# Second norm of a two-layer block: first sums on GpSimd, the last product one half later, the last block stored in three parts on two queues

## The chip, the cores and the metric

One Trainium2 chip, one program on 8 cores. Even cores run role a, odd cores role b (a branch on the core's number at the start). The metric is the device time of the slowest core in microseconds (us).

## What is computed

The reference, cut to its frame: an attention-like layer with its output projection, a norm, a mixture of eight low-rank products gated by a softmax, and a second norm.

```python
x = _layernorm(x + _L0_attn_ref(x, Wq, Wk, Wv, Wg, Ws, Wo, g_norm_weight), axis=-1)
x = _layernorm(x + _L0_ffn_ref(x, U, V, W1, b1, W2, b2), axis=-1)
...
def _layernorm(x, axis=-1, eps=1e-5):
    m = jnp.mean(x, axis=axis, keepdims=True)
    v = jnp.var(x, axis=axis, keepdims=True)
    return (x - m) / jnp.sqrt(v + eps)
...
    h = jax.nn.relu(jnp.einsum('bsd,de->bse', x, W1) + b1)
    alpha = jax.nn.softmax(jnp.einsum('bse,ek->bsk', h, W2) + b2, axis=-1)
    vx = jnp.einsum('krd,bsd->bskr', V, x)
    uvx = jnp.einsum('kdr,bskr->bskd', U, vx)
    out = jnp.einsum('bsk,bskd->bsd', alpha, uvx)
```

The input is 4 sequences of 2048 tokens with 2048 features. Matmuls take bf16 and sum in f32; norms are in f32.

## The kernel before

Each sequence goes to two cores. Role a takes its first 1152 tokens (9 blocks of 128), role b the last 896 (7 blocks). The program is a hand-written order of instructions for each engine; `Prog.wait` and `Prog.inc` put the semaphores between them, and an engine runs its own list strictly in order.

The part in question is the last one, from line 1159 on. For each block c of 128 tokens, the block's 2048 output features come in two halves of 1024 (h2 = 0 and 1):

- `u_pair` (L1184) runs 8 matmuls on TensorE into two PSUM banks that lie side by side (tiles `no`, `aw` or `p` in turn; in the last stretch three pairs of banks rotate).
- `u_part` (L1167) is one VectorE instruction on that half, a scalar_tensor_tensor (L1172): x1 = x1 * rstd + PSUM, with the sum of the result written to a column of `us`. ScalarE then squares the half (L294) and writes the sum of the squares to a column of `uq`. The mean of the first norm, `nb1`, isn't added to x1 but carried along as one number a token.
- `ln2` (L1207) turns the sums of both halves into mean, variance and reciprocal root. On VectorE, all on one column of 128 numbers: `e0` (square sum of the first half plus epsilon), `mu` (both sums, times 1/D), `d` (mu + nb1) and `nv` (d*d - e0). On ScalarE: Ln, then Exp, which gives 1/sqrt. Then again on VectorE: `nb` (-mu * rstd), with a scalar_tensor_tensor. Then two products of 1024 columns on GpSimd (`norm`, L1227, L1233) and two stores of 512 KB each from SyncE's queue (`ydma`, L305), on the semaphores OD0 and OD1.
- Of the last block the second half is done as two quarters of 512 columns (`split`), `ln2_early` (L1200) adds up what is known between them, and the two products are one of 1280 columns on VectorE and one of 768 on ScalarE, each with its own store from SyncE's queue.

`u_step` (L1273) sets the order: it issues `u_pair`, and after the first half of a block it runs the `ln2` of the block before, whole:

```python
        if h2 == 0 and behind:
            behind.pop(0)()
        if h2 == 1:
            behind.append(lambda: ln2(c, split))
```

Blocks 0 to 5 of role a are interleaved with other matmuls (L1281 to L1302); blocks 6, 7 and 8 come one after the other at the very end (L1322). So VectorE's list there is: half (6,0), ln2(5), half (6,1), half (7,0), ln2(6), half (7,1), half (8,0), ln2(7), two quarters of (8,1), ln2(8).

Of the kernel before, what the change touches and what calls it, by code (L numbers as in the profile page):

```python
# [15 lines left out]
D = 2048  # L16
# [123 lines left out]
def emit(nc, sh, role):  # L140
# [1043 lines left out]
    def u_pair(c, h2, npair, split=False):  # L1184

        two, parts = pairs[turn[0] % npair]
        turn[0] += 1
        ms = [u_bank(c, 2 * h2 + i, bank) for i, bank in enumerate(parts)]
        if split:
            u_part(c, 1, 1024, 512, parts[0][:, :], [ms[0]])  # L1190
            ln2_early(c)
            u_part(c, 2, 1536, 512, parts[1][:, :], [ms[1]])
        else:
            t = u_part(c, h2, h2 * 1024, 1024, two[:, 0:1024], [ms[1]])
            for bank in parts:
                set_free(bank, t)

    early = {}

    def ln2_early(c):  # L1200

        u, q = us[c % 3], uq[c % 3]
        e0 = v_ts1(q.ap(4, 1), q.ap(0, 1), eps_ap, ALU.add, [sums[(c, 0)][1]])
        s0 = v_tt(u.ap(4, 1), u.ap(0, 1), u.ap(1, 1), ALU.add, [sums[(c, 0)][0], sums[(c, 1)][0]])
        early[c] = (s0, e0)

    def ln2(c, split):  # L1207
# [4 lines left out]
        a1, q1 = sums[(c, last_)]  # L1212
        if split:
            a0, e0 = early[c]
        else:
            a0, q0 = sums[(c, 0)]
            e0 = v_ts1(q.ap(4, 1), q.ap(0, 1), eps_ap, ALU.add, [q0])
        mu = v_ts(u.ap(5, 1), u.ap(4 if split else 0, 1), u.ap(last_, 1), 1.0 / D, ALU.add, ALU.mult, [a0, a1])
        d = v_ts1(u.ap(6, 1), u.ap(5, 1), nb1.ap(c, 1), ALU.add, [mu])
        if split:  # L1220
            e0 = v_tt(q.ap(4, 1), q.ap(4, 1), q.ap(1, 1), ALU.add, [e0, sums[(c, 1)][1]])
        nv = v_stt(q.ap(5, 1), u.ap(6, 1), u.ap(6, 1), q.ap(4, 1), ALU.mult, ALU.subtract, [d, e0])
        l = s_act(m.ap(2, 1), q.ap(5, 1), AF.Ln, bias=q.ap(last_, 1), scale=-1.0, waits=[nv, q1])
        r = s_act(m.ap(3, 1), m.ap(2, 1), AF.Exp, scale=-0.5, waits=[l])
        nb = v_stt(u.ap(7, 1), u.ap(5, 1), -1.0, m.ap(3, 1), ALU.mult, ALU.mult, [r])

        def norm(eng, lo, n, sem):  # L1227
# [6 lines left out]
            ydma(yout[c * 128:c * 128 + 128, lo:lo + n], xs, sem, [o])  # L1234
            return o

        if split:
            norm("v", 0, 1280, "OD0")
            norm("s", 1280, 768, "OD1")
# [33 lines left out]
    def u_step(npair, split=False):  # L1273
        _, c, h2 = todo.pop(0)
        u_pair(c, h2, npair, split)
        if h2 == 0 and behind:
# [214 lines left out]
```

How the kernel before makes its waits and increments, by code:

```python
    def wait(self, eng, toks):  # L47
        for tok in toks:
            if tok is None:
                continue
            sem, n = tok
            if n <= 0 or self.seen[eng].get(sem, 0) >= n:
                continue
            self.seen[eng][sem] = n
            h = self.h[sem]
            self.streams[eng].append(lambda e, h=h, n=n: e.wait_ge(h, n))
# [4 lines left out]
    def inc(self, eng, sem, fn, dn=1):  # L61
        self.n[sem] += dn
        h = self.h[sem]
        self.streams[eng].append(lambda e, fn=fn, h=h, dn=dn: fn(e).then_inc(h, dn))
        return (sem, self.n[sem])
```

## Time and profile before

| what | value |
|---|---|
| median of 3 runs | 878.39 us (877.83 to 879.69) |
| the profiled execution: its time | 880.18 us |
| its span, slowest core (core 4, role a) | 878.6 us |
| spans of the 8 cores | 858.5 to 878.6 us |
| busy share: PE, DVE, ACT, POOL | 96%, 41%, 39%, 17% |
| granted TensorE clock, core 4 | 0.993 |
| moved by DMA | 77.45 MB, 88 GB/s |

The span runs from the first to the last instruction of a core; the run's time is longer by what lies around it (880.18 against 878.6). The profile's page shows the slowest core. In the 40 slices of 22 us of the page PE stands at 9 tenths or more in all but the first and the last, which has 3:

```
PE   3999999999999999999999999999999999999993
DVE  1121254545555545464545555464553000022244
ACT  0211255654656455555555654101222222223334
POOL 6000012221222112122121222001112000001223
```

In the rows further below, PE is TensorE, DVE VectorE, ACT ScalarE, POOL GpSimd and SPq SyncE's queue. A row of the timeline gives start, duration, engine, line, operation, output <- inputs, and in brackets how long the engine had been idle before and who released it.

### The profile page before, as it was taken

What the parts mean: (1) busy time and instruction counts of PE and PEld (TensorE: products, weight loads), DVE (VectorE), ACT (ScalarE), POOL (GpSimd) and SP (SyncE); (2) the same over time, 40 slices, a digit from 0 to 9 for tenths busy, and PEclk for the clock granted to TensorE, in tenths of its full rate; (3) what the DMA queues carried; (4) which work ended last, traced back from release to release, by engine and by line L of the source; (5) the groups of instructions that cost most, each with busy time, mean ns of one, the idle gap of its engine ahead of it and who ended that gap; (6) DMA issues with size and microseconds to landing.
All of it is one profiled execution on the core that took longest, in us unless ns stands there. A gap on an engine that the chain in (4) does not pass through costs nothing.

```text
span 878.6 us, 15119 instructions; the slowest of 8 cores (858.5 to 878.6 us)
## 1 busy us (share of the span) xinstructions
PE 842.3 (96%) x5521; PEld 454.6 (52%) x5585; DVE 363.4 (41%) x862; ACT 343.9 (39%) x747; POOL 149.1 (17%) x195
## 2 busy tenths in 40 slices
PE   3999999999999999999999999999999999999993
PEld 1444555555555555555555554444445666655551
DVE  1121254545555545464545555464553000022244
ACT  0211255654656455555555654101222222223334
POOL 6000012221222112122121222001112000001223
PEclk9999999999999999999999999999999999999997
DMA  8999802240522235222450117937903900006224
GB/s 149 172 169 171 147 1 49 50 94 3 97 49 49 45 54 97 49 43 38 114 97 1 36 69 166 285 118 112 176 0 60 215 15 1 1 1 144 97 97 195
DMA packets 13616, 77.45 MB, mean 88 GB/s; under 512 B 1632, under 2 KB 1632, under 8 KB 6624
## 3 DMA queue, kind: packets, MB, share of 16 engines
q0 software_dynamic: 9504, 57.51, 36.4%
q1 hardware_dynamic: 4032, 18.90, 5.5%
q8 instruction: 47, 0.77, 0.4%
q14 instruction: 33, 0.27, 0.1%
HBM read 124.47 MB, written 9.44 MB: 152 GB/s over the span
## 4 chain that ended last, share of the span: by engine, by line
PE 90%; DMA 5%; issue 2%; POOL 1%; DVE 1%; ACT 1%; POOLq 0%; DVEq 0%; ACTq 0%
PE p L247 64%; PE no L247 18%; DMA ws_a<-wsp 5%; PE tb L247 4%; PE aw L247 3%; PE st L247 1%; POOL xfm_a L301 1%; POOL ws_a L301 0%; ACT sqd_a L294 0%; DVE x_a L1172 0%; ACT mv_a L291 0%; POOLq L1388 0%; ACT x_a L291 0%; DVE bst_a L1008 0%; DVE x_a L267 0%
## 5 line engine op out<-in xcount | busy, mean ns | idle before, releaser
L247 PE MATMUL p<-s_a,xfm_a 128*128 128x512 bf16 x1117 | 253.0, 379 | 1.8
L247 PEld LDWEIGHTS p<-s_a,xfm_a 128*128 128x128 bf16 x1152 | 111.2, 98 | 123.9
L555 POOL TENSOR_TENSOR ng_a<-ng_a,gt_a 128x512 f32<-128x512 f32 x36 | 45.7, 1271 | 300.1 <-ACT gt_a L291 244.7
L247 PE MATMUL p<-x2fm_a,s_a 128*128 128x384 bf16 x512 | 87.5, 326 | 0.0
L267 DVE TENSOR_TENSOR awm_a<-aw,cbs 128x1024 bf16<-128x1024 f32 (+1 forms) x38 | 44.4, 1168 | 99.7 <-PE aw L247 99.7
L247 PE MATMUL p<-s_a,ofm_a 128*128 128x512 bf16 x325 | 74.6, 379 | 0.6
L247 PE MATMUL p<-xfm_a,wq_a 128*128 128x384 bf16 x384 | 66.2, 326 | 0.0
L247 PEld LDWEIGHTS p<-x2fm_a,s_a 128*128 128x128 bf16 x512 | 48.4, 97 | 32.1 <-issue 0.6
L247 PE MATMUL p<-xfm_a,wk_a 128*128 128x384 bf16 x384 | 64.4, 326 | 0.0
L247 PE MATMUL no<-s_a,ofm_a 128*128 128x512 bf16 x235 | 54.1, 379 | 0.3
L247 PEld LDWEIGHTS p<-s_a,ofm_a 128*128 128x128 bf16 x336 | 32.1, 98 | 36.1
L247 PEld LDWEIGHTS p<-xfm_a,wk_a 128*128 128x128 bf16 x384 | 37.1, 98 | 23.4
L297 ACT COPY ke_a<-tb 128x512 bf16<-128x512 bf16 x36 | 21.1, 585 | 69.6 <-PE tb L247 69.5
L247 PEld LDWEIGHTS p<-xfm_a,wq_a 128*128 128x128 bf16 x384 | 36.6, 98 | 22.1
L291 ACT ACTIVATE gt_a<-gt_a 128x512 f32<-128x512 f32 x72 | 45.3, 630 | 6.9 <-ACT gt_a L291 0.4
L247 PE MATMUL no<-x2fm_a,s_a 128*128 128x384 bf16 x256 | 43.6, 325 | 0.0
L585 POOL TENSOR_SCALAR dg_a<-cbs,psf_a 128x128 bf16<-128x128 bf16 x64 | 37.9, 601 | 26.2 <-DVE s1bd_a L279 26.1
L247 PE MATMUL p<-ws_a,xfm_a 128*128 128x512 bf16 x109 | 27.3, 397 | 15.3 <-DMA ws_a<-wsp 15.2
L276 DVE SCALAR_TENSOR_TENSOR ot_a<-no,rs_a,ng_a 128x128 bf16<-128x128 f32 x144 | 40.3, 342 | 0.3 <-ACT rs_a L291 0.3
L291 ACT ACTIVATE gt_a<-ng_a 128x512 f32<-128x512 f32 x36 | 22.7, 630 | 40.4 <-DVE ng_a L270 38.8
L291 ACT ACTIVATE hT_a<-p,cfs 128x384 bf16<-128x384 f32 x32 | 18.5, 578 | 47.6 <-PE st L247 42.4
L247 PEld LDWEIGHTS no<-s_a,ofm_a 128*128 128x128 bf16 x240 | 23.2, 98 | 26.4
(150 smaller groups left out, 1090.1 us busy)
## 6 DMA issues: line engine op xcount, KB each, us to landing
s_a<-w1p POOLq DMA_DIRECT2D x10, 1024.0 KB, 14.5
x_a<-x_main SPq DMA_DIRECT2D x9, 1024.0 KB, 13.0
s_a<-wvp POOLq DMA_DIRECT2D x8, 1024.0 KB, 18.6
s_a<-wgp POOLq DMA_DIRECT2D x8, 1024.0 KB, 12.0
s_a<-wop POOLq DMA_DIRECT2D x8, 1024.0 KB, 13.1
y<-x_a SPq DMA_DIRECT2D x16, 512.0 KB, 2.8
xfm_a<-xt_main POOLq DMA_DIRECT2D x12, 384.0 KB, 23.1
ws_a<-wsp POOLq DMA_DIRECT2D x8, 512.0 KB, 27.3
```

The lines of the kernel that those rows point to most:

```text
L247: return t.matmul(out, lhsT, rhs, start=start, stop=stop, is_transpose=tp, skip_group_check=skip)
L267: return vop(lambda v: v.tensor_tensor(out, a, b, op), waits)
L276: return vop(lambda v: v.scalar_tensor_tensor(out, a, s, b, op0, op1), waits)
L291: return sop(lambda s: s.activation(out, a, func, bias=bias, scale=scale), waits)
L297: return sop(lambda s: s.copy(out, a), waits)
L301: return P.inc("gpsimd", sem, lambda g: g.dma_start(out=out, in_=in_), 16)
L555: g_tok[it] = gop(lambda e: e.tensor_tensor(b, b, gt.ap(0, 512), ALU.mult), [sg, n])
L585: d = gop(lambda e, p=p: e.tensor_scalar(dg[b].ap(p * 128, 128), ident, pf[p], None, ALU.mult), [tp, t_cb, np_mm.get(it - 2)])
```

## The change

- `ln2_first` (new) does a block's first sums on GpSimd, right after its first half: `p0` = -sum/D - nb1 and `e0`, two one-column tensor_scalar operations. The scratch columns `u.ap(4)` and `q.ap(4)` hold them.
- `ln2` is left with two one-column operations on VectorE, `nd` (the negated shifted mean) and `nv`, both as tensor_scalar, where the second operand of each is given as a per-partition scalar. `mu` and `d` as such are gone; in the last block the sum with `uq` is a tensor_scalar too.
- `ln2_rows` (new) is the rest: `nb`, now a tensor_scalar, the products and the stores. `u_step` now takes one piece off `behind` at every step, so `ln2(c)` comes behind half (c+1,0) as before, and `ln2_rows(c)` behind half (c+1,1). For block 7 it is issued between the two quarters of (8,1).
- The last block goes out in three parts: 768 and 768 columns by VectorE, 512 by ScalarE; the first two from SyncE's queue, the third from ScalarE's (`sdma`, new).

```diff
--- before.py
+++ after.py
@@ -299,6 +299,10 @@
     def gdma(out, in_, sem, waits=()):
         P.wait("gpsimd", waits)
         return P.inc("gpsimd", sem, lambda g: g.dma_start(out=out, in_=in_), 16)
+
+    def sdma(out, in_, sem, waits=()):
+        P.wait("scalar", waits)
+        return P.inc("scalar", sem, lambda g: g.dma_start(out=out, in_=in_), 16)
 
     def ydma(out, in_, sem, waits=()):
         P.wait("sync", waits)
@@ -1188,21 +1192,34 @@
         ms = [u_bank(c, 2 * h2 + i, bank) for i, bank in enumerate(parts)]
         if split:
             u_part(c, 1, 1024, 512, parts[0][:, :], [ms[0]])
-            ln2_early(c)
+            ln2_second(c)
+            behind.pop(0)()
             u_part(c, 2, 1536, 512, parts[1][:, :], [ms[1]])
         else:
             t = u_part(c, h2, h2 * 1024, 1024, two[:, 0:1024], [ms[1]])
+            if h2 == 0:
+                ln2_first(c)
             for bank in parts:
                 set_free(bank, t)
 
-    early = {}
-
-    def ln2_early(c):
+    firsts = {}
+
+    def ln2_first(c):
 
         u, q = us[c % 3], uq[c % 3]
-        e0 = v_ts1(q.ap(4, 1), q.ap(0, 1), eps_ap, ALU.add, [sums[(c, 0)][1]])
-        s0 = v_tt(u.ap(4, 1), u.ap(0, 1), u.ap(1, 1), ALU.add, [sums[(c, 0)][0], sums[(c, 1)][0]])
-        early[c] = (s0, e0)
+        a0, q0 = sums[(c, 0)]
+        p0 = gop(lambda e: e.tensor_scalar(u.ap(4, 1), u.ap(0, 1), -1.0 / D, nb1.ap(c, 1), ALU.mult, ALU.subtract),
+                 [a0, *ln_tok[c], *s_used.get(c % 3, [])])
+        e0 = gop(lambda e: e.tensor_scalar(q.ap(4, 1), q.ap(0, 1), eps_ap, None, ALU.add),
+                 [q0, *s_used.get(c % 3, [])])
+        firsts[c] = (p0, e0)
+
+    def ln2_second(c):
+
+        u = us[c % 3]
+        p0, e0 = firsts[c]
+        p1 = v_ts(u.ap(4, 1), u.ap(1, 1), -1.0 / D, u.ap(4, 1), ALU.mult, ALU.add, [p0, sums[(c, 1)][0]])
+        firsts[c] = (p1, e0)
 
     def ln2(c, split):
 
@@ -1210,19 +1227,22 @@
         m, u, q = mv[c], us[b], uq[b]
         last_ = 2 if split else 1
         a1, q1 = sums[(c, last_)]
+        p0, e0 = firsts[c]
+        nd = v_ts(u.ap(5, 1), u.ap(last_, 1), -1.0 / D, u.ap(4, 1), ALU.mult, ALU.add, [a1, p0])
         if split:
-            a0, e0 = early[c]
-        else:
-            a0, q0 = sums[(c, 0)]
-            e0 = v_ts1(q.ap(4, 1), q.ap(0, 1), eps_ap, ALU.add, [q0])
-        mu = v_ts(u.ap(5, 1), u.ap(4 if split else 0, 1), u.ap(last_, 1), 1.0 / D, ALU.add, ALU.mult, [a0, a1])
-        d = v_ts1(u.ap(6, 1), u.ap(5, 1), nb1.ap(c, 1), ALU.add, [mu])
-        if split:
-            e0 = v_tt(q.ap(4, 1), q.ap(4, 1), q.ap(1, 1), ALU.add, [e0, sums[(c, 1)][1]])
-        nv = v_stt(q.ap(5, 1), u.ap(6, 1), u.ap(6, 1), q.ap(4, 1), ALU.mult, ALU.subtract, [d, e0])
+            e0 = v_ts1(q.ap(4, 1), q.ap(4, 1), q.ap(1, 1), ALU.add, [e0, sums[(c, 1)][1]])
+        nv = v_ts(q.ap(5, 1), u.ap(5, 1), u.ap(5, 1), q.ap(4, 1), ALU.mult, ALU.subtract, [nd, e0])
         l = s_act(m.ap(2, 1), q.ap(5, 1), AF.Ln, bias=q.ap(last_, 1), scale=-1.0, waits=[nv, q1])
         r = s_act(m.ap(3, 1), m.ap(2, 1), AF.Exp, scale=-0.5, waits=[l])
-        nb = v_stt(u.ap(7, 1), u.ap(5, 1), -1.0, m.ap(3, 1), ALU.mult, ALU.mult, [r])
+        if split:
+            ln2_rows(c, split, nd, l, r)
+        else:
+            behind.append(lambda: ln2_rows(c, split, nd, l, r))
+
+    def ln2_rows(c, split, nd, l, r):
+        b = c % 3
+        m, u = mv[c], us[b]
+        nb = v_ts(u.ap(7, 1), u.ap(5, 1), nb1.ap(c, 1), m.ap(3, 1), ALU.add, ALU.mult, [nd, r])
 
         def norm(eng, lo, n, sem):
             xs = x1[c].ap(lo, n)
@@ -1231,12 +1251,13 @@
             else:
                 o = (vop if eng == "v" else gop)(
                     lambda e: e.tensor_scalar(xs, xs, m.ap(3, 1), u.ap(7, 1), ALU.mult, ALU.add), [nb, r])
-            ydma(yout[c * 128:c * 128 + 128, lo:lo + n], xs, sem, [o])
+            (sdma if eng == "s" else ydma)(yout[c * 128:c * 128 + 128, lo:lo + n], xs, sem, [o])
             return o
 
         if split:
-            norm("v", 0, 1280, "OD0")
-            norm("s", 1280, 768, "OD1")
+            norm("v", 0, 768, "OD0")
+            norm("s", 1536, 512, "OD1")
+            norm("v", 768, 768, "OD0")
         else:
             norm("g", 0, 1024, "OD0")
             s_used[b] = [norm("g", 1024, 1024, "OD1"), l]
@@ -1273,7 +1294,7 @@
     def u_step(npair, split=False):
         _, c, h2 = todo.pop(0)
         u_pair(c, h2, npair, split)
-        if h2 == 0 and behind:
+        if behind:
             behind.pop(0)()
         if h2 == 1:
             behind.append(lambda: ln2(c, split))
```

VectorE, role a, from half (7,0) to half (7,1) and the `nb` of block 6. `x_a,us_a<-x_a,rst_a,p` is a half; `mv_a` holds what ScalarE gives. Before:

```order
L1172 SCALAR_TENSOR_TENSOR x_a,us_a<-x_a,rst_a,p 128x1024 [waits MM,GP]
L273 TENSOR_SCALAR uq_a<-uq_a,cfs 128x1
L270 TENSOR_SCALAR us_a<-us_a 128x1 [waits VE]
L273 TENSOR_SCALAR us_a<-us_a,nb_a 128x1 [waits VE]
L276 SCALAR_TENSOR_TENSOR uq_a<-us_a,uq_a 128x1 [waits VE]
L276 SCALAR_TENSOR_TENSOR us_a<-us_a,mv_a 128x1 [waits SC]
L1172 SCALAR_TENSOR_TENSOR x_a,us_a<-x_a,rst_a,no 128x1024 [waits MM]
```

And now:

```order
L1176 SCALAR_TENSOR_TENSOR x_a,us_a<-x_a,rst_a,p 128x1024 [waits MM,GP]
L270 TENSOR_SCALAR us_a<-us_a 128x1 [waits VE,GP]
L270 TENSOR_SCALAR uq_a<-us_a,uq_a 128x1 [waits VE,GP]
L1176 SCALAR_TENSOR_TENSOR x_a,us_a<-x_a,rst_a,no 128x1024 [waits MM]
L270 TENSOR_SCALAR us_a<-us_a,nb_a,mv_a 128x1 [waits SC]
```

Two small operations have left VectorE, and the one that waits for ScalarE (`waits SC`) stands behind the next half instead of ahead of it.

VectorE, role a, the last block, from its first quarter of half 1 to the end. Before:

```order
L1172 SCALAR_TENSOR_TENSOR x_a,us_a<-x_a,rst_a,p 128x512 [waits MM]
L273 TENSOR_SCALAR uq_a<-uq_a,cfs 128x1
L267 TENSOR_TENSOR us_a<-us_a 128x1 [waits VE]
L1172 SCALAR_TENSOR_TENSOR x_a,us_a<-x_a,rst_a,p 128x512 [waits MM]
L270 TENSOR_SCALAR us_a<-us_a 128x1 [waits VE]
L273 TENSOR_SCALAR us_a<-us_a,nb_a 128x1 [waits VE]
L267 TENSOR_TENSOR uq_a<-uq_a 128x1 [waits SC]
L276 SCALAR_TENSOR_TENSOR uq_a<-us_a,uq_a 128x1 [waits VE]
L276 SCALAR_TENSOR_TENSOR us_a<-us_a,mv_a 128x1 [waits SC]
L1233 TENSOR_SCALAR x_a<-x_a,mv_a,us_a 128x1280 [waits VE]
```

And now:

```order
L1176 SCALAR_TENSOR_TENSOR x_a,us_a<-x_a,rst_a,p 128x512 [waits MM]
L270 TENSOR_SCALAR us_a<-us_a 128x1 [waits GP,VE]
L270 TENSOR_SCALAR us_a<-us_a,nb_a,mv_a 128x1 [waits SC]
L1176 SCALAR_TENSOR_TENSOR x_a,us_a<-x_a,rst_a,p 128x512 [waits MM]
L270 TENSOR_SCALAR us_a<-us_a 128x1 [waits VE]
L273 TENSOR_SCALAR uq_a<-uq_a 128x1 [waits GP,SC]
L270 TENSOR_SCALAR uq_a<-us_a,uq_a 128x1 [waits VE]
L270 TENSOR_SCALAR us_a<-us_a,nb_a,mv_a 128x1 [waits SC]
L1253 TENSOR_SCALAR x_a<-x_a,mv_a,us_a 128x768 [waits VE]
L1253 TENSOR_SCALAR x_a<-x_a,mv_a,us_a 128x768
```

Two waits stand ahead of the last quarter now: one for GpSimd's sum of this block, and block 7's `nb`, which waits for ScalarE.

GpSimd, role a, its last instructions: the products of block 6, the first sums of block 8, the products of block 7. Before, the list had the products alone; now:

```order
L1253 TENSOR_SCALAR x_a<-x_a,mv_a,us_a 128x1024 [waits VE,SC]
L1253 TENSOR_SCALAR x_a<-x_a,mv_a,us_a 128x1024
L1211 TENSOR_SCALAR us_a<-us_a,nb_a 128x1 [waits VE,GP]
L1213 TENSOR_SCALAR uq_a<-uq_a,cfs 128x1 [waits SC]
L1253 TENSOR_SCALAR x_a<-x_a,mv_a,us_a 128x1024 [waits VE,SC]
L1253 TENSOR_SCALAR x_a<-x_a,mv_a,us_a 128x1024
```

Block 8's sums stand behind both products of block 6.

## Rows read from the trace of the kernel before

**Rows 1.** Spans and granted clock of a core of role a and one of role b

```profile
core 4: 878.6 us, clock 0.993
core 5: 859.1 us, clock 0.981
```

**Rows 2.** Waits of VectorE, core 4, 853 to 879 us: total, times, longest

```profile
DVE us_a L276 <- ACT mv_a L291: 4.4, 4, 1.2
```

**Rows 3.** Timeline, core 4: TensorE's pairs of banks and the half behind the first

```profile
853.92 1.24 PE L247 MATMUL no<-ut_a,vx_a 128*128 128x512 bf16 x5 [0.23 <-DVE vx_a L267]
...
855.34 1.28 DVE L1172 SCALAR_TENSOR_TENSOR x_a<-x_a,rst_a,no 128x1024 f32<-128x1024 f32 x1 [1.56 <-PE no L247]
...
860.20 1.89 PE L247 MATMUL aw<-ut_a,vx_a 128*128 128x512 bf16 x8
...
861.93 1.89 PE L247 MATMUL p<-ut_a,vx_a 128*128 128x512 bf16 x8
```

**Rows 4.** Timeline, core 4: half (7,0), norm of block 6, half (7,1)

```profile
859.98 1.28 DVE L1172 SCALAR_TENSOR_TENSOR x_a<-x_a,rst_a,p 128x1024 f32<-128x1024 f32 x1
...
861.54 1.15 ACT L294 ACTIVATE sqd_a<-x_a,nbs_a 128x1024 bf16<-128x1024 f32 x1
...
863.37 0.16 DVE L276 SCALAR_TENSOR_TENSOR us_a<-us_a,mv_a 128x1 f32<-128x1 f32 x1 [1.22 <-ACT mv_a L291]
863.48 1.28 DVE L1172 SCALAR_TENSOR_TENSOR x_a<-x_a,rst_a,no 128x1024 f32<-128x1024 f32 x1
863.77 2.37 POOL L1233 TENSOR_SCALAR x_a<-x_a,mv_a,us_a 128x1024 f32<-128x1024 f32 x2 [2.34 <-DVE us_a L276]
```

**Rows 5.** Timeline, core 4: the last block, from block 7's nb on

```profile
868.08 0.16 DVE L276 SCALAR_TENSOR_TENSOR us_a<-us_a,mv_a 128x1 f32<-128x1 f32 x1 [1.21 <-ACT mv_a L291]
868.47 2.37 POOL L1233 TENSOR_SCALAR x_a<-x_a,mv_a,us_a 128x1024 f32<-128x1024 f32 x2 [2.34 <-DVE us_a L276]
868.53 0.75 DVE L1172 SCALAR_TENSOR_TENSOR x_a<-x_a,rst_a,p 128x512 f32<-128x512 f32 x1 [0.30 <-issue]
...
869.39 0.28 DVE L267 TENSOR_TENSOR us_a<-us_a 128x1 f32<-128x1 f32 x1
869.60 0.73 DVE L1172 SCALAR_TENSOR_TENSOR x_a<-x_a,rst_a,p 128x512 f32<-128x512 f32 x1
...
870.45 0.21 DVE L270 TENSOR_SCALAR us_a<-us_a 128x1 f32<-128x1 f32 x1
...
870.89 0.15 DVE L267 TENSOR_TENSOR uq_a<-uq_a 128x1 f32<-128x1 f32 x1
871.12 0.19 ACT L294 ACTIVATION_READ_ACCUMULATOR sqd_a<-x_a,nbs_a 128x1 f32 x1
871.15 0.22 DVE L276 SCALAR_TENSOR_TENSOR uq_a<-us_a,uq_a 128x1 f32<-128x1 f32 x1
871.52 0.29 ACT L291 ACTIVATE mv_a<-uq_a 128x1 f32<-128x1 f32 x1 [0.22 <-DVE uq_a L276]
...
872.49 0.95 DVE L1233 TENSOR_SCALAR x_a<-x_a,mv_a,us_a 128x1280 f32<-128x1280 f32 x1
```

**Rows 6.** The page's groups: GpSimd's shortest operation

```profile
L585 POOL TENSOR_SCALAR dg_a<-cbs,psf_a 128x128 bf16<-128x128 bf16 x64 | 37.9, 601 | 26.2 <-DVE s1bd_a L279 26.1
```

**Rows 7.** SyncE's queue: stores of block 7, then of block 8, from first issue on

```profile
869.74 1.51 SPq L305 DMA_DIRECT2D y<-x_a  x2
...
873.51 0.81 SPq L305 DMA_DIRECT2D y<-x_a  x2
```

**Rows 8.** Busy time by stretch, core 4 (from:to, length, PE, PEld, DVE, ACT, POOL, PEclk, DMA share, GB/s)

```profile
870.50:873.25 2.75, 0.00 (x0) 0.00 (x0) 1.58 (x6) 2.07 (x5) 0.34 (x1) 0.50 0.94 378
873.50:874.25 0.75, 0.00 (x0) 0.00 (x0) 0.00 (x0) 0.01 (x1) 0.00 (x0) 0.50 0.06 22
874.25:877.00 2.75, 0.00 (x0) 0.00 (x0) 0.00 (x0) 0.00 (x0) 0.00 (x0) 0.50 0.96 380
877.00:878.60 1.60, 0.00 (x0) 0.00 (x0) 0.00 (x0) 0.00 (x0) 0.00 (x0) 0.50 0.05 12
```

## The prediction

> **What bounds the kernel now.** I read the spans of the cores first, then the page's 40 slices, the waits of VectorE in the last 25 us, and the timeline of that stretch. The cores of role a set the time; role b ends almost 20 us earlier and may change as it likes [rows 1]. TensorE is busy nine tenths and more up to the last slice, so up to about 853 us this change can save nothing: whatever VectorE waits for there lies beside matmuls. What counts is the tail of blocks 6, 7 and 8. There TensorE makes one pair of banks each 1.73 us (860.20 to 861.93) and is done at 861.93 + 1.89 = 863.82 [rows 3]. VectorE takes the last pair only at 868.53 and 869.60 [rows 5]: it is 4.7 us late, and the end of the kernel hangs on VectorE's list, not on TensorE. The reason stands in the waits: four times it sat in front of `nb` for ScalarE's Exp, 4.4 us in all, 1.2 us at the longest [rows 2]. Three of the four have halves queued behind them. Behind VectorE's last product come the stores: the last megabyte flows from 874.25 to 877.00 at a DMA share of 0.96, and 1.60 us later the span ends [rows 8].
>
> **`nb` one half later.** I lay out the new tail from the rows. A half can begin 0.18 us after its pair of banks (855.34 against 853.92 + 1.24) [rows 3]. Half (8,0), on the pair `aw` of 860.20, can so begin at 860.20 + 1.89 + 0.18 = 862.27, half (7,0), two pairs before, at 858.81 instead of 859.98 [rows 3, 4]. Nothing is in VectorE's way: a half keeps it 1.2 us and what is left of the norm some 0.5 us (two operations of 0.21, one behind the other), less than the 1.73 us of a pair. So it follows TensorE up to (8,0). From the start of such a half to `nb` of the block before took 863.37 - 859.98 = 3.39 us, by way of the square on ScalarE that starts at 861.54, Ln and Exp [rows 4]; ScalarE's order isn't changed. `nb` of block 7 comes then at 862.27 + 3.39 = 865.66, and the last quarter, which the change puts right behind it, 0.11 us later (863.37 to 863.48 [rows 4]): 865.77, before 869.60.
>
> **First sums on GpSimd.** On VectorE this takes away two operations of about 0.2 us a block. On GpSimd it adds two a block, and of block 8 they stand behind block 6's products. By the same steps block 6's `nb` comes at 858.81 + 3.39 = 862.20, the products 0.40 us later for 2.37 us (863.37, 863.77 [rows 4]), up to 864.97. No row shows a one-column operation on GpSimd. The nearest is 601 ns for 128 columns [rows 6], the floor VectorE's 0.21 [rows 5]. I take 0.6, the nearest in engine and kind, and 0.2 for the way to VectorE (from 0 to the 0.40 of the way in the other direction): the sum is there at 865.77, and VectorE still has one operation to make of it and then `nb`. I put the last quarter at 865.9, that is **3.7 us earlier**. The ends: 0.45 us from `nb` to the quarter, as in the last block now (868.08 to 868.53 [rows 5]), and a late sum make it 3.2; ScalarE coming round to the square of (8,0) 0.2 us sooner makes it 3.9. In blocks 0 to 5 the added sums lie beside matmuls and one reload of weights that GpSimd's queue issues there; what covers the wait for that is the five matmul tiles and more between its issue (L1284) and its use, each of 16 matmuls.
>
> **Other forms of the small operations.** With two operands from SBUF, the sum in the last block took 0.28 us at 869.39, while GpSimd's product of 868.47 ran, and ended where that product did; the same kind of sum took 0.15 at 870.89, when GpSimd was done. A tensor_scalar beside GpSimd's second product, at 870.45, took its normal 0.21 [rows 5]. So the new form escapes a hold of at most 1.2 us (half of 2.37) and in this trace of 0.13. On this the Trainium skill, "SBUF — State Buffer", section "Who interferes with whom", says that VectorE and GpSimd share one pair of ports, held for a whole instruction by whoever starts first, and that VectorE needs it for two SBUF inputs and for its fast modes. The trace agrees for the two inputs; by that rule the sum would stay as it is here, but not for the products, see the third rival.
>
> **The end of block 8's norm.** From the last quarter to the products it took 872.49 - 869.60 = 2.89 us. One operation less in VectorE's part is worth little: Ln started at 871.52, and it also waits for the square's sum, which ScalarE read out from 871.12 to 871.31, while `nv` ran from 871.15 to 871.37 [rows 5]. I give it 0.1, and take 0.05 back for the `nb` of 0.21 instead of 0.16. Products at 865.9 + 2.84 = 868.74.
>
> **Three stores.** The product of 1280 columns took 0.95 us, the first store was issued 873.51 - 872.49 = 1.02 us after its start [rows 5, 7]. 768 columns take 0.57 (in proportion) to 0.65 (with the 0.21 of one column as a fixed part); I take 0.65, issue at 868.74 + 0.72 = 869.46, and 0.75 us from there to the first bytes as before (873.50 to 874.25, [rows 8]): 870.21. But block 7's bytes are still under way then. Its products began at 868.47, and its stores keep the DMA engines at 0.94 up to 873.25, 4.8 us after [rows 5, 8]. Now they begin at 865.66 + 0.40 = 866.06 and so fill the engines up to 870.84. Only then do block 8's bytes get through, 0.63 us later than they could. The bytes are as many as before, at a share of 0.96 a second queue moves no more in the same time, so 2.75 us, then 1.60 to the end: 870.84 + 2.75 + 1.60 = 875.2 us of span. The issue on ScalarE's queue costs ScalarE nothing that is waited for, since it has no work left.
>
> **The sum.** 3.7 + 0.05 from VectorE, 0.3 from the shorter first product, less 0.63 for block 7's bytes: **3.4 us less than 878.6**. The profiled execution lasted 880.18, 1.8 more than the median of the three runs, so I expect 876.8 for a like execution and 878.39 - 3.4 = **875.0 us** as median. A difference under 0.2% (1.76 us) can't be told from none.
>
> **The rivals.**
> 1. *The stores don't queue up.* If block 8's first bytes get in among block 7's, and the three parts fill gaps, the 0.63 us isn't lost, and 874.3 us comes out. For it: the three runs of stores stand at 0.94 to 0.96, a little room. Against: that room is 4% of 5.5 us. Chance 0.13.
> 2. *The first store on ScalarE's queue is dear.* No row has a store from ScalarE. If it lands 1.7 to 3.4 us after the others, it takes the gain back down to within 0.2%: about 877.3. Against: it carries 256 KB of 1 MB and is issued before VectorE's second part. Or TensorE's pace to 853 us differs by as much for other reasons. Chance 0.10.
> 3. *VectorE's last products are held by GpSimd.* They run faster than a column a ns (1280 in 0.95 us [rows 5]), GpSimd's second product of block 7 ends at 866.06 + 2.37 = 868.43, and they want to start at 868.74. If GpSimd comes 0.3 us later, they have to wait for it, up to 1.2 us, and block 7's last store is later too: 2.2 us of gain, 876.2 us. For it: the margin is thin, and block 8's second sum stands ahead of those products. The rule on the port pair named above would have it so (its fast modes); no row here shows it for a product. Chance 0.16.
> 4. *GpSimd becomes the bound, and the kernel slower.* Half (6,0) at 855.34 gives block 5's `nb` at 858.73, products to 861.50 [rows 3, 4]. Behind them come in one row: two sums, block 6's products, two sums, block 7's products. At a price d of one sum block 7's products begin at 861.50 + 2.37 + 4d, their bytes flow until 4.8 later, then 2.75 + 1.60: 873.0 + 4d. At d = 0.6 this is 875.4, level with my sum. The end is where it was at d = 1.4 us, and slower by 0.2% from 1.85 us on, three times the 601 ns of [rows 6]. At 2.0: 881.0 of span, 880.8 as median. A row for 128 columns speaks against it, though no row for this form speaks at all. Chance 0.05.
>
> **How the numbers follow.** My forecast has 0.56, with 874.4 to 875.6 for itself. With the rivals, faster has 0.56 + 0.13 + 0.16 = 0.85, within 0.2% 0.10, slower 0.05. The range must take in rivals 1 and 3 and the better part of 2, and leaves out the fourth: 873.9 to 876.9.
>
> **What the profile of the changed kernel would show.** The waits of VectorE for `mv_a` in the last 25 us fall from 4.4 to 1.5 us or less. The last quarter starts 2.1 us after TensorE's last matmul, where it was 5.8. GpSimd's one-column sums take 0.6 us or less. Block 7's bytes and block 8's leave no gap. Up to 853 us TensorE's times are unchanged. I am wrong if VectorE waits for GpSimd by more than half a us ahead of the last quarter, if the last products start later than 2.9 us behind it, or if the last store to land is ScalarE's by more than 1 us.

## The result, and the profile after

The changed kernel took 876.65 us (median of 11 runs) against 879.13 us for the kernel before in the same comparison: a ratio of 0.9974, 95% interval 0.9965 to 0.9983, which is 2.3 us less (the two medians differ by 2.5). One of the 11 runs took 1000.25 us with the cores of one die at a clock of 0.85 to 0.88; the ratio leaves it out. A second comparison of the same two kernels gave 0.9965 (0.9953 to 0.9977). Both lie clear of no change; the gain is two to three microseconds where 3.4 were forecast.

TensorE's end moves by a microsecond or two from core to core and from execution to execution (862.07 to 863.82 us on role a's cores before, 860.95 to 862.60 after, 862.08 to 863.50 in the second profile of the same changed kernel), which is as much as the effects in question. So from here on the tail is measured on each core from the end of its own last matmul. Before, the span ended 14.8 us after that; now 12.2 to 12.4.

The profile after shows core 2 as the slowest. The spans:

```profile
core 0: 873.4 us, clock 0.994
core 1: 857.4 us, clock 0.985
core 2: 875.0 us, clock 0.996
```

Role b is still far ahead. The waits of VectorE in the tail, which were the argument in [rows 2], read in the changed kernel:

```profile
DVE us_a L270 <- ACT mv_a L291: 1.4, 3, 0.8
DVE us_a L270 <- POOL us_a L1211: 0.6, 1, 0.6
DVE uq_a L270 <- POOL x_a L1253: 0.4, 2, 0.2
```

4.4 us of waiting for ScalarE have become 1.4, and 0.6 us of waiting for GpSimd is new. The third line isn't such a wait, though it names GpSimd: it stands at `nv`, 0.18 us behind VectorE's own `nd`, and the same 0.18 us is put down to `nd` where GpSimd has no product under way. The timeline of core 2, to be laid beside [rows 3] to [rows 5]:

```profile
860.71 1.89 PE L247 MATMUL p<-ut_a,vx_a 128*128 128x512 bf16 x8
...
863.83 0.30 POOL L1211 TENSOR_SCALAR us_a<-us_a,nb_a 128x1 f32<-128x1 f32 x1
864.11 0.29 POOL L1213 TENSOR_SCALAR uq_a<-uq_a,cfs 128x1 f32<-128x1 f32 x1
...
864.31 0.21 DVE L270 TENSOR_SCALAR us_a<-us_a 128x1 f32<-128x1 f32 x1 [0.63 <-POOL us_a L1211]
864.47 0.27 DVE L270 TENSOR_SCALAR us_a<-us_a,nb_a,mv_a 128x1 f32<-128x1 f32 x1
864.66 0.74 DVE L1176 SCALAR_TENSOR_TENSOR x_a<-x_a,rst_a,p 128x512 f32<-128x512 f32 x1
...
864.97 2.37 POOL L1253 TENSOR_SCALAR x_a<-x_a,mv_a,us_a 128x1024 f32<-128x1024 f32 x2 [0.57 <-DVE us_a L270]
...
865.51 0.21 DVE L270 TENSOR_SCALAR us_a<-us_a 128x1 f32<-128x1 f32 x1
...
866.04 0.21 DVE L273 TENSOR_SCALAR uq_a<-uq_a 128x1 f32<-128x1 f32 x1 [0.31 <-issue]
...
867.86 1.27 DVE L1253 TENSOR_SCALAR x_a<-x_a,mv_a,us_a 128x768 f32<-128x768 f32 x2
```

The last matmul ends at 860.71 + 1.89 = 862.60, the last quarter starts at 864.66, 2.06 us later (5.78 before), the last products at 867.86, 5.26 us later (8.67 before). So 3.4 us were gained up to the last products, and only some 2.5 of them are left at the end. Where the last microsecond went, the busy time by stretch shows (columns as in [rows 8]):

```profile
867.00:869.50 2.50, 0.00 (x0) 0.00 (x0) 1.54 (x3) 1.10 (x3) 0.35 (x1) 0.69 0.98 388
869.50:872.25 2.75, 0.00 (x0) 0.00 (x0) 0.00 (x0) 0.00 (x0) 0.00 (x0) 0.50 1.01 390
872.25:872.50 0.25, 0.00 (x0) 0.00 (x0) 0.00 (x0) 0.00 (x0) 0.00 (x0) 0.50 0.53 201
872.50:873.25 0.75, 0.00 (x0) 0.00 (x0) 0.00 (x0) 0.00 (x0) 0.00 (x0) 0.50 0.16 66
873.25:875.00 1.75, 0.00 (x0) 0.00 (x0) 0.00 (x0) 0.00 (x0) 0.00 (x0) 0.50 0.03 11
```

As forecast, the stores of blocks 7 and 8 now follow without a gap. But they don't end together: most DMA engines are done at about 872.4, and for almost a microsecond more a few go on, at a share of 0.16, then 0.03. Before, the share was 0.96 up to 877.00, and the last bytes came 0.2 us later [rows 8].

### The profile page after: what moved, and what is told of

It is laid out like the page before. It is cut to its first block, busy times and chain, and to the rows that moved or that the text cites. A ratio compares the mean times of both kernels' runs of the same rounds, so it can differ in the third digit from the quotient of the medians.

```text
span 875.0 us, 15154 instructions; the slowest of 8 cores (857.1 to 875.0 us)
## 1 busy us (share of the span) xinstructions
PE 841.5 (96%) x5521; PEld 454.4 (52%) x5585; DVE 362.1 (41%) x845; ACT 343.8 (39%) x747; POOL 154.6 (18%) x213
## 4 chain that ended last, share of the span: by engine, by line
PE 90%; DMA 5%; issue 1%; POOL 1%; DVE 1%; ACT 0%; POOLq 0%; DVEq 0%; ACTq 0%
PE p L247 64%; PE no L247 18%; DMA ws_a<-wsp 5%; PE tb L247 4%; PE aw L247 3%; PE st L247 1%; POOL xfm_a L301 1%; POOL ws_a L301 0%; POOL x_a L1253 0%; POOLq L1409 0%; ACT mv_a L291 0%; ACT sqd_a L294 0%; DVE x_a L1176 0%; DVE us_a L270 0%; DVE x_a L1253 0%
## 6 DMA issues: line engine op xcount, KB each, us to landing
s_a<-wgp POOLq DMA_DIRECT2D x8, 1024.0 KB, 12.1
```

## The experiments

All times in the table are from the traces, from the end of a core's last matmul, over the four cores of role a.

| kernel | last quarter starts | last products start | end of the span | ratio to before (95%) |
|---|---|---|---|---|
| before | 5.78 | 8.67 | 14.81 to 14.87 | 1 |
| the change | 2.06 | 5.26 | 12.23 to 12.42 | 0.9974 (0.9965 to 0.9983) |
| nb_later_only | 2.51 | 6.29 | 12.47 to 13.56 | 0.9982 (0.9972 to 0.9993) |
| nb_early_again | 5.51 | 8.71 | 15.34 to 15.39 | 1.0007 (0.9998 to 1.0017) |
| sums_on_vector | 2.06 | 4.94 | 12.15 to 12.20 | 0.9967 (0.9955 to 0.9978) |
| two_input_forms | 2.65 | 6.51 | 12.86 to 12.98 | 0.9974 (0.9965 to 0.9984) |
| two_parts_one_queue | 2.06 | 5.26 | 12.32 to 12.49 | one run, 876.83 us |
| three_parts_one_queue | 2.06 | 5.26 | 12.32 to 12.39 | one run, 877.16 us |
| no_store_before_last | 2.06 | 5.26 | 11.47 to 11.59 | one run, 875.48 us |
| stream_shift | 2.06 | 4.94 | 12.17 to 12.19 | one run, 877.67 us |
| norm_earlier | 1.01 | 4.70 | 12.21 to 12.30 | 0.9975 (0.9965 to 0.9985) |
| norm_earlier_split | 1.01 | 4.70 | 12.03 to 12.15 | 0.9975 (0.9964 to 0.9985) |
| roles_swapped | 2.06 | 4.94 | 10.64 to 10.80 | 1.0036 (1.0023 to 1.0049) |

A kernel with one run has no ratio; the one run of before beside these took 880.16 us. Ratios that differ by under 0.001 can hardly be told from each other. The first two columns can, since they repeat within 0.03 us over four cores.

**1. nb_later_only: one part alone.** The kernel before, with only this:

```diff
             ln2_early(c)
+            behind.pop(0)()
...
+        if split:
+            ln2_rows(c, split, l, r)
+        else:
+            behind.append(lambda: ln2_rows(c, split, l, r))
+
+    def ln2_rows(c, split, l, r):
...
         nb = v_stt(u.ap(7, 1), u.ap(5, 1), -1.0, m.ap(3, 1), ALU.mult, ALU.mult, [r])
...
-        if h2 == 0 and behind:
+        if behind:
```

> The kernel before, with one thing of the change: nb and the products of a block stand one half later. Sums stay on VectorE in their old forms, the last block goes out in two parts on one queue. Measured from TensorE's last matmul to the end of the span on a core of role a (before 14.8 us, the change 12.4). Theory A (the place of nb is the whole gain): 12.3 to 12.7 us, ratio 0.997 to 0.998, last quarter 2.0 to 2.3 us after the last matmul. Theory B (GpSimd's sums and the other forms carry a good part): 13.3 us or more, ratio 0.9985 or more.

The end came to 12.5 to 13.0 us on three cores and to 13.56 on the fourth. The last quarter started at 2.51 us, 0.45 later than in the change, and the last products at 6.29, 1.03 later. That lies nearer to theory A than to B, though the last quarter, the ratio and two of the four tails are outside A's figures. The timeline of core 4, whose last matmul ended at 862.36, shows on what VectorE spent the difference (`nv` of block 7, the last quarter, `nv` of block 8):

```profile
863.14 0.74 DVE L276 SCALAR_TENSOR_TENSOR uq_a<-us_a,uq_a 128x1 f32<-128x1 f32 x1
...
864.87 0.75 DVE L1172 SCALAR_TENSOR_TENSOR x_a<-x_a,rst_a,p 128x512 f32<-128x512 f32 x1
...
866.46 1.07 DVE L276 SCALAR_TENSOR_TENSOR uq_a<-us_a,uq_a 128x1 f32<-128x1 f32 x1
```

And GpSimd's products on the same core:

```profile
861.50 2.37 POOL L1242 TENSOR_SCALAR x_a<-x_a,mv_a,us_a 128x1024 f32<-128x1024 f32 x2 [1.51 <-DVE us_a L276]
865.16 2.37 POOL L1242 TENSOR_SCALAR x_a<-x_a,mv_a,us_a 128x1024 f32<-128x1024 f32 x2 [1.28 <-DVE us_a L276]
```

`nv`, an operation on one column that took 0.22 us before [rows 5], lasts 0.74 and 1.07 us and ends at 863.88 and 867.53, to a hundredth where the products end (863.87, 867.53). Moving `nb` also moves the products, and now they lie beside the next block's `nv`. So the place of `nb` alone brings 3.3 of the 3.7 us at the last quarter, 2.4 of the 3.4 at the last products, and 1.3 to 2.4 of the 2.5 at the end; the rest of the change brings what is missing.

**2. nb_early_again: the rest of the change without that part.** The changed kernel with `ln2_rows` run at once and `u_step` as before:

```diff
             ln2_second(c)
-            behind.pop(0)()
...
-        if split:
-            ln2_rows(c, split, nd, l, r)
-        else:
-            behind.append(lambda: ln2_rows(c, split, nd, l, r))
+        ln2_rows(c, split, nd, l, r)
...
-        if behind:
+        if h2 == 0 and behind:
             behind.pop(0)()
```

> The changed kernel, with nb and the products put back ahead of the next half. Theory A: the tail is as long as before, 14.3 to 14.8 us from the last matmul to the end, ratio 0.9995 to 1.0, waits of VectorE for mv_a in the tail 4 us or more. Theory B: 13.5 us or less, ratio under 0.9985.

```profile
DVE us_a L270 <- ACT mv_a L291: 5.4, 4, 1.5
```

The wait for ScalarE is back, 5.4 us in all, and the tail of 15.3 us is half a microsecond longer than before the change: the sums on GpSimd, the other forms and the three stores give nothing by themselves. Theory B falls; the end lies even beyond the 14.3 to 14.8 us of theory A, and experiment 9 shows on what. The place of `nb` is what makes the rest worth anything.

**3. two_input_forms: the forms in the new order.** `nd`, `nv`, `nb` and the sums of the last block as scalar_tensor_tensor and tensor_tensor:

```diff
-        nd = v_ts(u.ap(5, 1), u.ap(last_, 1), -1.0 / D, u.ap(4, 1), ALU.mult, ALU.add, [a1, p0])
+        nd = v_stt(u.ap(5, 1), u.ap(last_, 1), -1.0 / D, u.ap(4, 1), ALU.mult, ALU.add, [a1, p0])
...
-        nv = v_ts(q.ap(5, 1), u.ap(5, 1), u.ap(5, 1), q.ap(4, 1), ALU.mult, ALU.subtract, [nd, e0])
+        nv = v_stt(q.ap(5, 1), u.ap(5, 1), u.ap(5, 1), q.ap(4, 1), ALU.mult, ALU.subtract, [nd, e0])
```

> The changed kernel, with the small operations on VectorE as scalar_tensor_tensor and tensor_tensor (two operands from SBUF) again, same order. If GpSimd's products hold such operations: nv, nd or the sum of squares of a block is found lasting over 0.5 us beside a product, and the products of the last block start 0.3 to 1.2 us later than 5.26 us after the last matmul. If they don't: durations 0.15 to 0.28 us, same start within 0.1 us.

Core 4, whose last matmul ended at 861.77:

```profile
861.03 2.37 POOL L1253 TENSOR_SCALAR x_a<-x_a,mv_a,us_a 128x1024 f32<-128x1024 f32 x2 [1.02 <-DVE us_a L276]
...
862.40 1.00 DVE L276 SCALAR_TENSOR_TENSOR uq_a<-us_a,uq_a 128x1 f32<-128x1 f32 x1 [0.17 <-DVE us_a L276]
...
864.42 0.74 DVE L1176 SCALAR_TENSOR_TENSOR x_a<-x_a,rst_a,p 128x512 f32<-128x512 f32 x1
864.73 2.37 POOL L1253 TENSOR_SCALAR x_a<-x_a,mv_a,us_a 128x1024 f32<-128x1024 f32 x2 [0.79 <-DVE us_a L276]
...
865.28 0.65 DVE L276 SCALAR_TENSOR_TENSOR us_a<-us_a 128x1 f32<-128x1 f32 x1
...
866.11 1.00 DVE L276 SCALAR_TENSOR_TENSOR uq_a<-us_a,uq_a 128x1 f32<-128x1 f32 x1
```

Each `nv` beside a product is held until that product ends (862.40 + 1.00 = 863.40 = 861.03 + 2.37), one a block. So is `nd` of the last block: 0.65 us, up to the end of the first of the two products (865.28 + 0.65 = 865.93, half of 2.37 behind 864.73). The last quarter starts 0.6 us later than in the change (2.65 against 2.06), the last products 1.25 us. At the end of the span it is 0.5 to 0.6 us. In the change, `nv` as a tensor_scalar whose second operand is a per-partition scalar takes 0.27 us in all nine blocks, beside a product or not. The Trainium skill, "SBUF — State Buffer", section "Who interferes with whom", has this as a lock on a shared pair of ports for a VectorE instruction with two SBUF inputs; here the trace agrees to a hundredth of a microsecond. That a per-partition scalar isn't such an input is what these runs show.

**4. sums_on_vector: no sums on GpSimd.** `p0` and `e0` go back to VectorE, just ahead of their use:

```diff
-        p0 = gop(lambda e: e.tensor_scalar(u.ap(4, 1), u.ap(0, 1), -1.0 / D, nb1.ap(c, 1), ALU.mult, ALU.subtract),
...
+        p0 = v_ts(u.ap(4, 1), u.ap(0, 1), -1.0 / D, nb1.ap(c, 1), ALU.mult, ALU.subtract, [a0, *ln_tok[c]])
```

> The changed kernel, with the two first sums of a block on VectorE in front of where they are used. Theory A: VectorE keeps up with TensorE all the same (two operations of 0.2 us in a pair of 1.73 us), the last quarter is no later than now (2.06 us after the last matmul) and may be 0.1 to 0.2 us earlier, since the wait of 0.6 us for GpSimd goes; tail 12.2 to 12.6 us. Theory B: VectorE falls behind, the last quarter 2.4 us or more after the last matmul, tail 12.8 us or more.

The last quarter starts at 2.06 us, exactly as with GpSimd, because the wait for `nb` of block 7 sets it, and the wait of 0.6 us for GpSimd is gone. The last products are even 0.32 us earlier; experiment 5 tells why. GpSimd's part of the change brings nothing.

**5. stream_shift: a gap that goes by place.** In the timeline after, the sum of squares of block 8 starts at 866.04, half a microsecond behind `nd`, with "0.31 <-issue" as the reason; before, the first quarter had 0.30 of it at 868.53 [rows 5].

```diff
     for i in range(3):
-        z = v_set(s2bd[i].ap(0, 512), 0.0)
+        for lo, n in ((0, 128), (128, 128), (256, 128), (384, 64), (448, 64)):
+            z = v_set(s2bd[i].ap(lo, n), 0.0)
```

> The changed kernel with 12 more instructions at the start of VectorE's list (three memsets cut in pieces). In both kernels VectorE has a gap of 0.35 to 0.39 us that nothing releases, each time at a place in its list that is a multiple of 128 instructions from the last such place (187, 571, 699, 827, 1576). If it goes by place: it moves 12 instructions up, ahead of the first of the last two quarters, the sum of squares of block 8 follows nd at 0.13 to 0.2 us instead of 0.53, and the products start at 4.9 us instead of 5.26. If it goes by the instruction, it stays. Theory C: the tail stays at 12.3 to 12.4 us though the products are earlier; theory D: 12.0 to 12.1 us.

Core 0, whose last matmul ended at 863.86:

```profile
866.77 0.21 DVE L270 TENSOR_SCALAR us_a<-us_a 128x1 f32<-128x1 f32 x1
866.95 0.21 DVE L273 TENSOR_SCALAR uq_a<-uq_a 128x1 f32<-128x1 f32 x1
...
868.80 1.27 DVE L1254 TENSOR_SCALAR x_a<-x_a,mv_a,us_a 128x768 f32<-128x768 f32 x2
```

The gap is gone from there and the products start at 4.94 us: 12 instructions more at the start of the program, 850 us earlier, save 0.32 us of VectorE's tail. sums_on_vector had the same 4.94; it too has another number of instructions ahead of the last block's norm, and no gap shows in that norm. Counted in the kept traces, semaphore instructions included and the first as 0, the gap of the change stands ahead of VectorE's instruction 1595; in norm_earlier (experiment 8) instruction 1595 is the last `nb`, and the gap stands ahead of that. Of these 0.32 us some 0.2 arrive at the end of the span (12.17 to 12.19 against 12.23 to 12.42). That falls between theories C and D.

**6. two_parts_one_queue and three_parts_one_queue: the stores of the last block.**

```diff
-            (sdma if eng == "s" else ydma)(yout[c * 128:c * 128 + 128, lo:lo + n], xs, sem, [o])
+            ydma(yout[c * 128:c * 128 + 128, lo:lo + n], xs, sem, [o])
...
-            norm("v", 0, 768, "OD0")
-            norm("s", 1536, 512, "OD1")
-            norm("v", 768, 768, "OD0")
+            norm("v", 0, 1280, "OD0")
+            norm("s", 1280, 768, "OD1")
```

> The changed kernel with the last block in two parts again (1280 columns on VectorE, 768 on ScalarE), both stores from SyncE's queue. Theory C: the first store is issued 0.3 us later, but its bytes would still queue behind block 7's, tail 12.3 to 12.6 us. Theory D: 12.7 us or more.

The other keeps three parts, all on SyncE's queue, ScalarE's part last:

```diff
-            (sdma if eng == "s" else ydma)(yout[c * 128:c * 128 + 128, lo:lo + n], xs, sem, [o])
+            ydma(yout[c * 128:c * 128 + 128, lo:lo + n], xs, sem, [o])
...
             norm("v", 0, 768, "OD0")
+            norm("v", 768, 768, "OD0")
             norm("s", 1536, 512, "OD1")
-            norm("v", 768, 768, "OD0")
```

> The changed kernel with all three stores of the last block on SyncE's queue, ScalarE's part last. Theory C: tail 12.3 to 12.5 us, the second queue moves nothing. Rival: the store from ScalarE's queue takes turns with SyncE's and so holds back its last one; then 12.1 us or less on one queue.

Both end where the change does, within 0.1 us (12.32 to 12.49, 12.32 to 12.39). Neither the third part nor the second queue is worth anything here: the first store is issued 0.27 us later in two parts (6.28 against 6.01 us after the last matmul), and its bytes queue behind block 7's anyway.

**7. no_store_before_last: the last stores without others ahead of them.** This kernel leaves out the two stores of block 7, so its output is incomplete and only its times count.

```diff
-            (sdma if eng == "s" else ydma)(yout[c * 128:c * 128 + 128, lo:lo + n], xs, sem, [o])
+            if split or c != NM - 2:
+                (sdma if eng == "s" else ydma)(yout[c * 128:c * 128 + 128, lo:lo + n], xs, sem, [o])
```

> The changed kernel without the two stores of the last block but one (that block of y isn't written). Theory C (the end of the kernel is set by the bytes of blocks 7 and 8, 2 MB on 16 DMA engines, and by one engine that runs late): the tail from the last matmul to the end falls from 12.4 to 11.0 to 11.4 us, and all DMA engines end within 0.3 us. Theory D (it is set by the last block's norm, whose products start at 5.26 us): 12.2 to 12.4 us, unchanged.

The tail falls by 0.8 to 0.9 us, to 11.5, though the products stand where they did. So the bytes of block 7 do hold up block 8's, as in theory C, though C had asked for 11.0 to 11.4 us and for engines that end together. Even with nothing queued ahead they don't. Core 4, the stretch of the last stores and what follows it:

```profile
868.80:871.50 2.70, 0.00 (x0) 0.00 (x0) 0.00 (x0) 0.00 (x0) 0.00 (x0) 0.50 0.96 372
871.50:872.25 0.75, 0.00 (x0) 0.00 (x0) 0.00 (x0) 0.00 (x0) 0.00 (x0) 0.50 0.24 81
```

For 0.75 us a share of 0.24 trails behind the full stretch. So there are two causes, the queue of bytes and engines that are late for another reason.

**8. norm_earlier and norm_earlier_split: was more to be had?** Here `nd`, `nv`, Ln and Exp of a block stand right behind its second half, and the last block's sums are on VectorE; the second kernel also cuts block 7's first product and store in two.

```diff
...
-        if behind:
-            behind.pop(0)()
         if h2 == 1:
-            behind.append(lambda: ln2(c, split))
+            if behind:
+                behind.pop(0)()
+            ln2(c, split)
...
```

> The changed kernel with the whole norm half a block earlier: nd, nv, Ln and Exp of a block right behind its second half, nb and products one half later as now, and the last block's first sums on VectorE. The bytes of block 7 and 8 set the end, so what counts is when block 7's products start. Expected: products of block 7 at 1.2 to 1.5 us after the last matmul (now 2.37), last quarter at 1.0 to 1.3 (now 2.06), last products at 4.2 to 4.5 (now 5.26), tail 11.2 to 11.6 us, ratio about 0.996. If the end were set elsewhere: tail unchanged at 12.2 to 12.4.

> The kernel norm_earlier with the first product and store of block 7 cut in two of 512 columns, so that its first bytes leave about 0.45 us sooner. If bytes set the end: tail 0.2 to 0.45 us shorter than norm_earlier. If the last block's norm sets it by then: the same within 0.1 us.

VectorE and GpSimd did what was expected, apart from the gap of experiment 5, which fell on the last `nb` (products at 4.70, not 4.2 to 4.5): last quarter at 1.01 us, block 7's products at 1.19. And the end hardly moved, 12.2 and 12.1 us. A microsecond of VectorE's chain is gone and a tenth or three of it arrives. The change itself was run once more beside them (after_again):

> The changed kernel once more, beside the next two on one chip: ratio 0.997 to 0.998, tail from the last matmul to the end 12.2 to 12.4 us.

It came to 0.9965 (0.9953 to 0.9977) with a tail of 12.34 to 12.46. Neither of the two beat the change: by the ratio, both stand 0.001 behind it, which the intervals don't separate. On core 4 of norm_earlier the stretches read:

```profile
866.25:869.00 2.75, 0.00 (x0) 0.00 (x0) 1.54 (x3) 1.29 (x3) 0.26 (x1) 0.54 0.94 369
869.00:869.15 0.15, 0.00 (x0) 0.00 (x0) 0.00 (x0) 0.00 (x0) 0.00 (x0) 0.50 0.31 109
869.15:871.75 2.60, 0.00 (x0) 0.00 (x0) 0.00 (x0) 0.00 (x0) 0.00 (x0) 0.50 0.99 367
871.75:872.25 0.50, 0.00 (x0) 0.00 (x0) 0.00 (x0) 0.00 (x0) 0.00 (x0) 0.50 0.47 184
872.25:873.65 1.40, 0.00 (x0) 0.00 (x0) 0.00 (x0) 0.00 (x0) 0.00 (x0) 0.50 0.16 63
```

There is even a small gap between block 7's and block 8's bytes (0.31), so theory C in its first form, the sum of the bytes, doesn't hold this end up any more. What stands there instead is late engines: 1.4 us at 0.16.

**9. roles_swapped: what makes engines late.** The DMA view of the changed kernel from the first store of the last block to the last byte (core 2, 868.6 to 873.45, 40 slices of 0.12 us) has the late engines, down to a single one at 25 GB/s, and instruction packets, three among the stores and one behind them:

```profile
DMA  9999999799999889898979999999998222210001
GB/s 439 372 439 372 372 372 439 304 448 406 388 397 465 329 338 405 321 363 338 405 304 448 397 431 431 397 372 422 414 397 313 102 101 101 101 51 25 25 25 68
...
q14 instruction: 4, 0.03, 1.6%
```

Where role a's lists end, each engine jumps over role b's. Put role a second, and there is nothing to jump over:

```diff
-            with eng.If(eng.partition_id() % 2 == 0):
-                for fn in progs[0].streams[name]:
+            with eng.If(eng.partition_id() % 2 == 1):
+                for fn in progs[1].streams[name]:
                     fn(eng)
             with eng.Else():
-                for fn in progs[1].streams[name]:
+                for fn in progs[0].streams[name]:
```

> The changed kernel with the two roles swapped in the program's branch, so that role a's lists stand last and end without a jump over role b's. In the runs so far 15 of the 16 DMA engines are done with the stores some 0.9 us before the last one (share 0.06 to 0.07, that is 1 of 16), and packets on the instruction queues fall into this stretch; before the change the last stores had none until they were through, and all engines ended together. Theory E (fetches of instructions behind the jump delay one engine): fewer instruction packets of 8 KB between block 7's stores and the end, all engines end within 0.3 us, tail 11.5 to 11.9 us instead of 12.4, ratio 0.0005 to 0.001 under the changed kernel's. If the late engine has another cause: it is as late as now, tail 12.2 to 12.5.

Core 4, the same view from 874.8 to 878.95, then the stretches:

```profile
DMA  9999999989999699987999999989999989999892
```

```profile
872.75:873.50 0.75, 0.00 (x0) 0.00 (x0) 0.05 (x1) 0.57 (x4) 0.75 (x1) 0.50 0.00 0
873.50:876.25 2.75, 0.00 (x0) 0.00 (x0) 1.54 (x3) 0.88 (x2) 0.36 (x1) 0.50 0.97 389
876.25:878.90 2.65, 0.00 (x0) 0.00 (x0) 0.00 (x0) 0.00 (x0) 0.00 (x0) 0.50 1.01 388
878.90:879.80 0.90, 0.00 (x0) 0.00 (x0) 0.00 (x0) 0.00 (x0) 0.00 (x0) 0.50 0.01 0
```

All engines end together, the view has no instruction packets, and the span ends 0.9 us behind the last bytes, not 1.6. The tail is 10.7 us, 1.5 shorter than stream_shift's with products at the same 4.94 us: more than theory E had asked.

The other traces fit it. Read from their DMA packets on role a's cores, in us after the last matmul:

| kernel | last instruction packet that starts over 0.1 us ahead of the end of the stores | 95% of the last megabyte stored | end of the last store packet |
|---|---|---|---|
| before | 9.7 to 9.8 (ahead of block 8's bytes) | 13.1 | 13.4 |
| nb_early_again | 12.2 | 13.0 to 13.1 | 13.8 |
| the change | 9.0 | 9.9 to 10.1 | 10.6 to 10.9 |
| roles_swapped | none | 9.7 to 9.8 | 9.9 |

nb_early_again has the order of before and still late engines, and an instruction packet among its last stores, where before has none: this is where its end goes past that of before. Before also had a pause between the bytes of blocks 7 and 8 (a share of 0.06 from 873.50 to 874.25 [rows 8]), in which a late engine could catch up. The engines of roles_swapped end together without one (0.97, then 1.01), so it isn't needed for that. The 13.56 us of nb_later_only's core 0 are late engines too: on all four cores 95% of the last megabyte was stored 10.7 to 10.8 us after the last matmul, and the last packet ended at 11.1 to 12.3, on core 0 last.

Theory E's other figure, a ratio 0.0005 to 0.001 under the change's, didn't come: the time as a whole is worse, ratio 1.0036, since role a now begins with the jump. Its first matmuls, core 4, after the change and with the roles swapped:

```profile
11.14 3.19 PE L247 MATMUL p<-ws_a,xfm_a 128*128 128x512 bf16 x8 [11.14 <-DMA ws_a<-wsp]
```

```profile
15.85 3.57 PE L247 MATMUL p<-ws_a,xfm_a 128*128 128x512 bf16 x8 [15.85 <-DMA ws_a<-wsp]
```

Over role a's cores the first matmul comes at 15.3 to 15.9 us instead of 11.1 to 12.0, and the last one at 868.05 to 869.12 instead of 860.95 to 862.60. So some 4 us are lost up to the first matmul (4.7 on core 4), and almost 3 more behind it, all of them by about the hundredth matmul (at 45.7 to 46.1 us instead of 38.1 to 39.2), for 1.7 gained at the end. The early jump is left as the reason for the late start by argument; what was measured is that the first loads land later.

## Why the prediction was right, and where it wasn't

The direction was right and so was the main mechanism; the size was too large: 3.4 us against 2.5 in the tail and 2.3 (1.5 to 3.1) in the first comparison. The time of 876.65 us lies in the range of 873.9 to 876.9, but near its upper end, and outside the 874.4 to 875.6 that the forecast gave for itself. 0.7 us of that come from the kernel before, which had 879.13 us in this comparison and not 878.39. That the gain is almost rival 3's 2.2 us is chance, since its mechanism didn't occur. And two of the three signs of being wrong that the prediction named did occur: VectorE waited 0.63 us for GpSimd ahead of the last quarter (more than half a us), and the last products started 3.20 us behind it (more than 2.9). Neither turned out to cost much; the steps below say why. The third didn't: ScalarE's bytes were in before SyncE's last ones. Step by step:

- *VectorE, not TensorE, sets the end, and the waits for Exp are why*: right. nb_early_again brings the waits and the whole tail back.
- *The last quarter 2.1 us after the last matmul*: 2.06 measured. The steps from [rows 3] and [rows 4] held.
- *Other forms, worth 0.13*: mis-sized. In the trace of before block 6's products ran from 863.77 to 866.14 beside two halves and were through before the next `nv` came at 866.64, so only one small operation, in the last block, met a product. In the new order `nv` of blocks 6, 7 and 8 each lies beside one. With two inputs from SBUF the last quarter would be at 2.65 us and the last products at 6.51 (two_input_forms), so this edit carries 0.6 us of the 3.7 at the quarter, 1.25 of the 3.4 at the products, and 0.5 to 0.6 of the end. The hold was named and bounded (up to 1.2 us); that the change itself would move the products onto these operations was missed.
- *GpSimd's one-column sum at 0.6, floor 0.2*: 0.30. The last quarter waited for it 0.63 us, but `nb` of block 7 would have kept it until nearly the same time: sums_on_vector has the same 2.06. Worth nothing, cost nothing. Rival 4 is out: its price would have had to be six times that.
- *From the last quarter to the products 2.84*: 3.20. The extra 0.36 is the gap of the instruction stream, which had stood ahead of the first quarter and now stands inside block 8's norm. The prediction had it only as a bound ("0.45 us from nb to the quarter"), tied to that instruction and not to its place. Taking it away gives back 0.2 us at the end (stream_shift).
- *Block 7's bytes cost 0.63*: the mechanism is right, and no_store_before_last gives 0.8 to 0.9. Rival 1 is out. The second queue moves nothing, as said, and neither does the third part: the 0.3 us given for "the shorter first product" was covered by that same queue of bytes.
- *2.75 us for the last megabyte, then 1.60 to the end*: here the missing microsecond went. By the sum the bytes end at 870.84 + 2.75 = 873.59, 9.77 us after the last matmul, and most of them do (872.4 less 862.60 is 9.8). But the sum lets all engines end together, as in before, where no instruction packet fell among the last megabyte; in the changed kernel one does, and some DMA engines are up to 0.9 us late. roles_swapped, where the packets are gone, ends its last bytes 9.8 to 9.9 us after the last matmul. It also shows that of the 1.60 us some 0.7 belong to the jump at the end.
- Rival 3 (VectorE's last products held by GpSimd): block 7's second product ended at 864.97 + 2.37 = 867.34, half a microsecond ahead of them; they ran in 0.67 us each. It didn't occur, and not only because block 8's norm was later than reckoned: in stream_shift, with the products at 4.94 us, GpSimd is still done 0.2 us ahead of them. Rival 2 didn't either: the changed kernel ends as three_parts_one_queue does.

Open is why a few instruction packets go with engines that are so late. In the change's tail (core 2) three of them, of 0.31 us each, fall between block 7's first bytes and the end of the bulk. That is less than half of the 2.4 us or so by which the four engines that end last are late, taken together (an estimate from the packets' times). And in norm_earlier the late stretch is longer (1.4 us at 0.16) than in the change (0.75). That engines end together without such packets was seen in before and in roles_swapped, that they end late with them in nb_early_again and in the change and its variants. That the jump at the end of role a's lists is what brings the packets rests on roles_swapped alone, in which the whole program's start moved too.

## What to carry to other kernels

A wait of an in-order engine is best filled with the next piece of its own work, but moving it also moves what it releases: look at what each released instruction will then lie beside. In these runs VectorE's small operations with two SBUF inputs stood still while GpSimd's products ran (up to 1.07 us instead of 0.22); written with the one column as a per-partition scalar they didn't (0.27). When the compute side of a tail has been cut, the end belongs to the stores and to whatever else uses their engines, and a sum that takes the old distance from last product to last byte promises too much.

## What was not expected of the hardware

- VectorE's list has a gap of some 0.4 us by place (0.30 to 0.31 of it shows as idle time), and ScalarE's one of 0.32 to 0.33. Counted in the same way, in the traces of before and after, those on VectorE that no wait hides stand ahead of its instructions 571, 699, 827 and 1595, all multiples of 128 apart. With 12 more instructions at the start (stream_shift) they stand ahead of 443, 827 and 1211: places on the same grid of 128, other instructions. That took the last one off the critical path. What is fetched or refilled there, no run shows.
- A one-column tensor_scalar takes 0.30 us on GpSimd and 0.21 to 0.27 on VectorE; GpSimd's answer to VectorE takes about 0.2 us (863.83 + 0.30 to 864.31).
- Which of two branches a core runs matters at both ends of the program: for role a in the second branch, the first matmul came some 4 us later (4.7 on core 4), the last one almost 7, and the stretch from there to the end was 1.5 us shorter than with the same products in the first.
